# Complex attention on one core: score matmuls alternate between two 64-row halves, and the split weights of the weighted sum are streamed side by side

## What was changed

Scores: two banks, one for each head (half of the partitions), are filled together, and consecutive matmuls alternate between rows 0 to 63 and rows 64 to 127. Weighted sum: `wT` holds the high and low part of a block side by side, so that one load of `v_hi` is followed by one matmul of 256 columns (both parts) and one load of `v_lo` by one of 128; a block takes 256 columns of PSUM, so there are 8 jobs of one bank in place of 4, the low product is copied out by ScalarE and the high one added to it by VectorE. The turned V goes into banks 4 to 7 as before. The 16 turning copies stand in groups of four between the `k_lo` evictions on VectorE, and the wait for the magnitudes and exponentials comes two V evictions later on ScalarE.

```diff
-        wT = pair("wT", [P, GH, P])
+        wT = sb("wT", [P, GH, 2, P], F32R)
...
-        OJ = [(h, gq) for h in range(HC) for gq in range(G // 4)]
+        OJ = [(h, g2) for h in range(HC) for g2 in range(G // 2)]
...
-        ring = Ring(kinds)
+        places = [list(range(NB))] * 4 + [list(range(NB - len(TJ), NB)), list(range(NB))]
+        ring = Ring(kinds, sum(places, []))
...
+        def o_place(j):
+            h, g2 = OJ[j]
+            return oT[:, h, :, g2 * 64:(g2 + 1) * 64].rearrange("p n (g t) -> p g n t", t=32)
+
+        def o_parts(j):
+            return banks[j][:].rearrange("p (g s n t) -> p s g n t", s=2, n=N, t=32)
...
-                for j, (h, gq) in enumerate(OJ):
+                for j, (h, g2) in enumerate(OJ):
                     ps = take(j0 + j)
-                    for g4 in range(4):
-                        g = 4 * gq + g4
-                        lhs = [v[:, g, h].rearrange("p r d -> p (r d)") for v in v_]
-                        rhs = [x[:, h * G + g, :] for x in wT]
-                        mm = three(nc, ps[:, g4 * P:(g4 + 1) * P], lhs, rhs, True, True)
+                    for i in range(2):
+                        g = 2 * g2 + i
+                        hi, lo = [v[:, g, h].rearrange("p r d -> p (r d)") for v in v_]
+                        both = wT[:, h * G + g]
+                        nc.tensor.matmul(ps[:, 2 * i * P:2 * (i + 1) * P], hi, both.rearrange("p s f -> p (s f)"),
+                                         start=True, stop=False)
+                        mm = nc.tensor.matmul(ps[:, 2 * i * P:(2 * i + 1) * P], lo, both[:, 0], start=False, stop=True)
                     mm.then_inc(filled, 1)
...
-                    for j in SJ:
-                        ps = take(j_s + j)
+                    for i in range(len(SJ) // HC):
+                        both = [take(j_s + HC * i + h) for h in range(HC)]
                         for x in range(2):
-                            gh = 2 * j + x
-                            h, g = gh // G, gh % G
-                            rows = slice(h * HD, (h + 1) * HD)
-                            out = ps[:, x * 2 * P:(x + 1) * 2 * P]
+                            g = 2 * i + x
                             for ri, ks in ((0, slice(KR_, NKI_ + 1)), (1, slice(KI_, KR_ + 1))):
-                                mm = three(nc, out, [t[rows, ri, g, :] for t in q_],
-                                           [t[rows, g, ks, :].rearrange("p s f -> p (s f)") for t in k_],
-                                           ri == 0, ri == 1)
-                        mm.then_inc(filled, 1)
+                                for nth, (a, b) in enumerate(((0, 0), (0, 1), (1, 0))):
+                                    for h, ps in enumerate(both):
+                                        rows = slice(h * HD, (h + 1) * HD)
+                                        mm = nc.tensor.matmul(ps[:, x * 2 * P:(x + 1) * 2 * P], q_[a][rows, ri, g, :],
+                                                              k_[b][rows, g, ks, :].rearrange("p s f -> p (s f)"),
+                                                              start=ri == 0 and nth == 0, stop=ri == 1 and nth == 2)
+                                        if x == 1 and ri == 1 and nth == 2:
+                                            mm.then_inc(filled, 1)
...
+            def low_products(it, fill, jobs):
+                act.wait_ge(s_out, (it + 1) * 16)
+                for j in jobs:
+                    act.wait_ge(filled, fill + j + 1)
+                    nc.scalar.activation(o_place(j), o_parts(j)[:, 1], ACT.Identity).then_inc(s_olo, 1)
...
-                    if j == 2:
+                    if j == 4:
                         magnitudes(it)
-                    if j == 4:
+                    if j == 6:
                         exponentials(it)
...
+                low_products(it, it * n_j + j_o, range(4))
+                if last:
+                    split_weights(c + 1, range(2, SLOTS))
+                low_products(it, it * n_j + j_o, range(4, len(OJ)))
                 for j in TJ:
...
-            def outputs(j0, fill, jobs):
+            def outputs(fill, at, jobs):
                 for j in jobs:
-                    h, gq = OJ[j]
                     dve.wait_ge(filled, fill + j + 1)
-                    nc.vector.tensor_copy(oT[:, h, :, gq * BANK // N:(gq + 1) * BANK // N].rearrange("p n (g t) -> p g n t", t=32),
-                                          banks[(j0 + j) % NB][:].rearrange("p (g n t) -> p g n t", n=N, t=32)
-                                          ).then_inc(freed["dve"], 1)
+                    dve.wait_ge(s_olo, at + j + 1)
+                    nc.vector.tensor_tensor(o_place(j), o_parts(j)[:, 0], o_place(j), ALU.add).then_inc(freed["dve"], 1)
...
                 softmax_a(it)
-                softmax_b(it)
...
+                softmax_weights(it)
+                for j, (ri, n) in enumerate(KJ):
+                    if j % 2 == 0:
+                        turn_weights(j // 2)
+                    if j == len(KJ) - 2:
+                        weights_hi(it)
+                    if j == len(KJ) - 1:
+                        weights_lo(it)
+                    cols = slice(n * 32, (n + 1) * 32)
+                    split(j, j_k + j, 1, ri, n, k_[1][:, :, 1 - ri, cols], k_[0][:, :, 1 - ri, cols])
+                expand(it)
+                for j, (ri, n) in enumerate(QJ):
+                    cols = slice(n * 32, (n + 1) * 32)
+                    split(len(KJ) + j, j_q + j, 0, ri, n, q_[1][:, ri, :, cols], q_[0][:, ri, :, cols])
```

More of the change, by code:

```diff
@@ L37, with __init__ @@
 class Ring:
-    def __init__(self, readers):
+    def __init__(self, readers, at=None):
         self.readers = readers
+        self.at = at or [j % NB for j in range(len(readers))]
         self.per = {r: readers.count(r) for r in set(readers)}
@@ L48, in bank @@
     def bank(self, j):
-        return j % NB
+        return self.at[j]
     def filled(self, j, it):
@@ L55, in before @@
     def before(self, j, it):
[L57 to L60, removed]
+        earlier = [k for k in range(j) if self.at[k] == self.at[j]]
+        last = max(earlier or [k for k in range(len(self.readers)) if self.at[k] == self.at[j]])
         r = self.readers[last]
-        return r, it * self.per[r] + self.nth(last) + 1
+        return r, it * self.per[r] + self.nth(last) + 1 + (self.per[r] if earlier else 0)
 def three(nc, out, lhs, rhs, first, last):
@@ L572, in stage_attend @@
         s_wthi, s_wtlo, s_wThi, s_wTlo = (sem(n) for n in ("weights_hi_ready", "weights_lo_ready", "wT_hi_ready", "wT_lo_ready"))
-        s_out = sem("oT_stored")
+        s_olo, s_out = sem("oT_low_products"), sem("oT_stored")
         STEPS = KD * NQ
@@ L632, in expand @@
                 pool.wait_ge(s_wtlo, it + 1)
-                nc.gpsimd.tensor_tensor(wT[1][:].rearrange("p a (n t) -> p (a n) t", t=32),
-                                        f32(wt_[1][:]).rearrange("p a n -> p (a n)").unsqueeze(2).to_broadcast([P, GH * N, 32]),
-                                        const.mask[:].unsqueeze(1).to_broadcast([P, GH * N, 32]),
+                nc.gpsimd.tensor_tensor(wT[:, :, 1].rearrange("p a (n t) -> p a n t", t=32),
+                                        f32(wt_[1][:]).unsqueeze(3).to_broadcast([P, GH, N, 32]),
+                                        const.mask[:].unsqueeze(1).unsqueeze(1).to_broadcast([P, GH, N, 32]),
                                         ALU.mult).then_inc(s_wTlo, 1)
@@ L754, in step @@
                 if last:
-                    split_weights(c + 1, range(SLOTS))
+                    split_weights(c + 1, range(2))
+                low_products(it, it * n_j + j_o, range(4))
+                if last:
+                    split_weights(c + 1, range(2, SLOTS))
+                low_products(it, it * n_j + j_o, range(4, len(OJ)))
                 for j in TJ:
@@ L763, in step @@
                     act.wait_ge(filled, ring.filled(j_s + j, it))
-                    nc.scalar.activation(sq[:, j // HB, 2 * (j % HB):2 * (j % HB) + 2].rearrange("p a r f -> p (a r f)"),
+                    a0 = j % HC * HB + j % HB // HC * 2
+                    nc.scalar.activation(sq[:, j // HB, a0:a0 + 2].rearrange("p a r f -> p (a r f)"),
                                          banks[ring.bank(j_s + j)][:], ACT.Square).then_inc(freed["act"], 1)
@@ L777, in _ @@
             exponentials(STEPS)
+            low_products(STEPS, STEPS * n_j, range(len(OJ)))
         @block.vector
@@ L792, in softmax_a, with softmax_weights @@
                                         ALU.subtract).then_inc(s_dif, 1)
-            def softmax_b(it):
+            def softmax_weights(it):
                 dve.wait_ge(s_ex, it + 1)
@@ L802, in softmax_b, with turn_weights, weights_hi, weights_lo @@
                 dve.wait_ge(s_w, it + 1)
[L804 to L807, removed]
+            def turn_weights(n):
+                for m in range(N):
```

(46 more changed lines are left out.)

## The program it belongs to

```python
qr = heads(sr @ Wq_r.T + bq_r)   # and qi, kr, ki, vr, vi likewise
ar = einsum('bhnd,bhmd->bhnm', qr, kr) + einsum('bhnd,bhmd->bhnm', qi, ki)
ai = einsum('bhnd,bhmd->bhnm', qi, kr) - einsum('bhnd,bhmd->bhnm', qr, ki)
mag = sqrt(ar ** 2 + ai ** 2 + 1e-08) * HD ** (-0.5)
w = softmax(mag, axis=-1)
out_r = einsum('bhnm,bhmd->bhnd', w, vr)      # out_i with vi
```

## Where the time went without the edit

| | us |
|---|---|
| median of 3 runs | 1741.97 (1739.88 to 1742.09) |
| profiled execution, own time | 1744.45 |
| its span in the profile | 1742.8 |
| TensorE matmul busy in the span | 1513.5 (87%) |
| VectorE busy | 1049.7 (60%) |
| ScalarE busy | 821.2 (47%) |
| GpSimd busy | 244.2 (14%) |

### Its profile

The page is one execution under the profiler, slowest core; times in us unless marked ns, Lnnn a source line. Parts: engine busy times, 40 slices in busy tenths (PEclk is TensorE's granted clock), DMA queues, the critical chain, the costliest instruction groups (busy, mean ns, idle before and its releaser), DMA issues. The chain is left out here.

```text
span 1742.8 us, 27084 instructions
## 1 busy us (share of the span) xinstructions
PE 1513.5 (87%) x10113; PEld 1405.6 (81%) x10113; DVE 1049.7 (60%) x1537; ACT 821.2 (47%) x1287; POOL 244.2 (14%) x91
## 2 busy tenths in 40 slices
PE   6899899999999999996699999999998237776785
PEld 5799889999999999996598888888886236665674
DVE  5600266786687777676343343433432899999974
ACT  4322366565575565553343343423331666666522
POOL 2300022322222322223220020020000000000002
PEclk9999999999999999997799999999999568888777
DMA  6233200111110022000432332333130511111011
GB/s 206 106 111 136 87 38 24 60 61 48 60 60 24 24 96 97 24 24 25 121 101 69 86 109 66 80 96 97 49 116 29 197 52 49 54 54 60 6 54 48
DMA packets 56943, 126.56 MB, mean 73 GB/s; under 512 B 4864, under 2 KB 27712, under 8 KB 54720
## 3 DMA queue, kind: packets, MB, share of 16 engines
q1 hardware_dynamic: 54720, 117.55, 20.6%
q0 software_dynamic: 2176, 8.39, 1.3%
HBM read 75.07 MB, written 50.86 MB: 72 GB/s over the span
## 5 line engine op out<-in xcount | busy, mean ns | idle before, releaser
L68 PE MATMUL bank<-hT_hi,fold_hi 128*128 x768 | 222.3, 289 | 14.2 <-DVE k_lo L847 9.2
L69 PE MATMUL bank<-hT_lo,fold_hi 128*128 x768 | 218.3, 284 | 0.0
L70 PE MATMUL bank<-hT_hi,fold_lo 128*128 x768 | 218.2, 284 | 0.0
L68 PEld LDWEIGHTS bank<-hT_hi,fold_hi 128*128 128x128 f32 x768 | 148.2, 193 | 20.5 <-DVE k_lo L847 12.4
L68 PE MATMUL bank<-out_hi,woT_hi 128*128 128x256 f32 x512 | 150.4, 294 | 11.9 <-DVE out_lo L1133 7.8
L68 PE MATMUL bank<-intT_hi,attn_hi 128*128 128x512 f32 x384 | 150.8, 393 | 7.2 <-DVE attn_lo L1141 6.3
L69 PE MATMUL bank<-intT_lo,attn_hi 128*128 128x512 f32 x384 | 150.1, 391 | 0.0
L70 PE MATMUL bank<-intT_hi,attn_lo 128*128 128x512 f32 x384 | 149.9, 390 | 0.0
L69 PEld LDWEIGHTS bank<-hT_lo,fold_hi 128*128 128x128 f32 x768 | 148.5, 193 | 0.0
L70 PEld LDWEIGHTS bank<-hT_hi,fold_lo 128*128 128x128 f32 x768 | 148.3, 193 | 0.0
L69 PE MATMUL bank<-out_lo,woT_hi 128*128 128x256 f32 x512 | 146.2, 286 | 0.0
(11 more groups left out here) (225 smaller groups left out, 3945.6 us busy)
## 6 DMA issues: line engine op xcount, KB each, us to landing
attended<-oT SPq DMA_DIRECT2D x17, 1024.0 KB, 3.8
out_in<-attended SPq DMA_DIRECT2D x64, 256.0 KB, 6.9
states<-z_out SPq DMA_DIRECT2D x16, 1024.0 KB, 4.7
folded_weights<-fold_out SPq DMA_DIRECT2D x32, 384.0 KB, 2.3
carry<-folded_weights SPq DMA_DIRECT2D x32, 384.0 KB, 4.7
z_in<-states SPq DMA_DIRECT2D x5, 2048.0 KB, 7.8
carry<-states SPq DMA_DIRECT2D x3, 2048.0 KB, 8.0
int_rows<-in_L_rec_int_Wr POOLq DMA_DIRECT2D x4, 1024.0 KB, 5.7
```

Of the source, the lines that this page charges most:

```text
L68: nc.tensor.matmul(out, lh, rh, start=first, stop=False)
L69: nc.tensor.matmul(out, lh, rl, start=False, stop=False)
L70: return nc.tensor.matmul(out, ll, rh, start=False, stop=last)
```

## Timing with the edit

New time over old: 1.0089, so slower.

The kernel after took 1758.44 us (median of 4 runs, 1754.09 to 1758.95) against 1742.03 us of the kernel before in the same comparison: a ratio of 1.0089, 95% interval 1.007 to 1.0109. It is slower by 0.9%, where 1685 us was forecast.

What follows compares the result with a forecast made beforehand. TensorE was taken to set the pace at 36.73 us a step; of 8.1 us saved, 4.4 net in 13 plain steps and about 1 in three others make 60 us, 57 after imperfect pairing: 1685 us, range 1664 to 1712.

Steps and rivals of the forecast that it cites:

- The step that failed: Ahead of the weighted sum: TensorE, its scores ending earlier, waits about 2 us for the low weights' spreading (3.65 us).
- 3.7 us a step: Weighted sum: 48 matmuls costing 5.4 us become 32 at most 0.12 us each, so 1.7 us go.
- 8.1 us a step of work saved: TensorE's sum per step: scores 5.8 us, weighted sum 1.7, K's bank wait 0.6; not all of it remains.
- 1 us of gain each: Three steps that also split the next chunk's weights: only about 1 us net, against 4.4 in 13 plain steps.
- Matmuls on the two halves of the rows run side by side: Score phase: 96 matmuls a step, 11.5 us at 0.12 us each, take 5.8 in pairs, so 5.8 us go.
- Q's wait for banks: Bank wait in the attention stage, which the prediction calls K's: 0.6 us a step, should vanish.
- The strongest way to the other side: Scores stay at 0.12 us each, VectorE's additions delay V's turning 0.3 us a step beyond savings: about 1748 us; slower 0.05.

## Review

### Why the prediction was wrong

The main cause of the outcome: the change made the two spreadings of the softmax weights (each multiplies one part of the split weights with the mask into `wT`, the high part on VectorE and the low part on GpSimd) start together, and these two operations run one after the other. VectorE's took 5.55 us in place of 2.82, TensorE waited 4.7 us ahead of the weighted sum in each of 16 steps, and did the weighted sum at a granted clock of 0.51 to 0.69. With GpSimd's spreading left out and GpSimd idle meanwhile, and nothing moved on VectorE, VectorE's took 2.29 us and the kernel 1679.25 us in place of 1758.44.

- **The step that failed.** The prediction let TensorE wait "about 2 us" for the low part's spreading, which it priced at GpSimd's 3.65 us, and gave VectorE's own no term, as if it ran beside it for nothing. Together they cost 5.8 us, from GpSimd's start at 580.47 to VectorE's end at 586.25. With the 2.14 us added that VectorE's needs behind GpSimd's end, the forecast wait would have been about 4.1 us, by an estimate; 4.7 us were measured. The profile before had shown it: there GpSimd's operation ran from 599.70 to 603.35, VectorE's from 602.67 to 605.49, and the latter too ended 2.14 us after the former.

```profile
602.67 2.82 DVE L814 TENSOR_TENSOR wT_hi<-weights_split_hi,same_token 128x2048 fp32r<-128x2048 f32 x1
```

So 2.82 us is not the operation's own length: for 0.67 us of it GpSimd's was still running. At the last spreading of the kernel after VectorE went first, took 2.28 us, and GpSimd's took 5.61:

```profile
839.64 2.28 DVE L838 TENSOR_TENSOR wT<-weights_split_hi,same_token 128x2048 fp32r<-128x2048 f32 x1
839.80 5.61 POOL L640 TENSOR_TENSOR wT<-weights_split_lo,same_token 128x2048 fp32r<-128x2048 f32 x1 [22.49 <-DVE weights_split_lo L835]
```

- **Why the interleaving brought it about.** The copies were put between the `k_lo` evictions so that Q need not wait for banks. That moved the split weights, which start GpSimd, from ahead of the evictions to their end, 0.23 us ahead of VectorE's spreading. With the copies put back together, ahead of the evictions, there was no wait ahead of the weighted sum, and the kernel took 1689.66 us, although Q then waits 1.9 us in most steps. That this is close to the 1685 us forecast is in part chance: it is another kernel, without the interleaving, and its three steps that end a chunk still lost 4.1 us each. In the kernel before, the interleaving alone cost 148 us (1890.34 us).
- **The clock, which the prediction left out.** The forecast put the weighted sum at 3.7 us a step. After 4.7 us without work TensorE did it, in the step looked at, in 6.41 us at a granted clock of 0.55, mostly at 1.2 GHz: 2.7 us more. The forecast had 8.1 us a step of work saved; the wait and the slower weighted sum leave 0.7 of them. With other matmuls in that wait the clock stayed at 1.00, a block (one matmul of 256 and one of 128 columns) took 0.23 us in place of 0.43, and the kernel 1733.7 us: 25 us were the clock's. The other 54 of the 79 us that went when GpSimd's spreading was left out are, by an estimate, the wait's own: there it fell from 4.7 to 1.4 us, 3.3 us in each of 16 steps, which makes 53.
- **The steps that end a chunk.** In three steps VectorE also splits the weights of the next chunk. The prediction gave them 1 us of gain each; they lost 7.4 us, 22 us in all three. Their splittings stood ahead of the additions that free the banks for the turned V: with the additions first they took 40.7 us in place of 44.2 and the kernel 11 us less. What keeps them above the plain steps after that was not tried: they are 4.2 us longer there, and 5.4 us longer with the copies put back together as well. VectorE's 7.2 us of splitting is the likeliest reason, but this is argued, not shown.
- **What was right.** Matmuls on the two halves of the rows run side by side in a long stream: one pair every 0.12 us. A 256-column block costs 0.23 us at the full clock, 3.7 us for 16, as estimated. Q's wait for banks, which was to vanish, went from 9.2 to 0.5 us in all. The strongest way to the other side that I named, pairs that do not hold up, was the wrong one: the loss came from VectorE and GpSimd.

The Trainium skill, "SBUF — State Buffer", section "Who interferes with whom", says that a VectorE instruction with two inputs in SBUF contends with a GpSimd instruction that reads SBUF, that this is an exclusive lock, and that the order of issue decides which of the two blocks. The trace agrees in both orders: 5.55 us for VectorE when second, 5.61 for GpSimd when second, 2.28 and 3.64 when first.

### What to carry to other kernels

Before moving work on VectorE, look which GpSimd operations it will newly fall beside; where both read two operands from SBUF, as here, add their times instead of taking the longer (3.64 + 2.14 us here, not 3.64). A VectorE duration that is longer than another run of the same operation is a hint of such a wait: here 2.82 against 2.28 us in the same profile. And a gain on TensorE that ends in a wait may be given back twice, once in the wait and once at the lower clock behind it (0.43 against 0.23 us for a block).

### What the runs showed of the hardware

- Two matmuls of 64 rows and 256 columns on different halves of the rows, into different banks, start together and keep a pitch of 0.12 us per pair through 48 pairs, with their weight loads. The Trainium skill, "TensorE: Matmul & The Clock Gate", section "Part 3: Packing small matmuls — row/col tiling", says that matmuls that fill only part of the array, placed on different tiles of it, run concurrently; the trace agrees, at twice the rate of single ones.
- The granted clock did not fall with the wait itself: in the kernel with the interleaving alone TensorE did the first 0.6 us behind a wait of 3.9 us at a pitch of 0.11 us, and only then went to 0.21. Behind waits of 1.9 us (ahead of Q, copies together) the pitch was 0.12 us at once. With the copies together and the additions first, the turning of V behind a wait of 1.59 us took 3.22 us at a granted clock of 0.58 in one step, and 1.97 us at 1.00 behind waits of 1.59 and 1.71 us in two others. So the length of the wait alone does not tell it in these runs.
